# Block and slot numbers of layers 0 and 1: one 32-bit table entry per pair in place of packed bytes

**Trace summary.** One profiled execution on the slowest core, in us unless ns is written; L12 is line 12 of the kernel. 1 busy time (PEld: TensorE's weight loads), 2 busy tenths in 40 slices (PEclk: granted clock), 3 DMA queues, 4 the chain that ended last, 5 costly groups with the idle time before them and its releaser, 6 DMA issues. The chain is left out here.

```text
span 9801.8 us, 196934 instructions
## 1 busy us (share of the span) xinstructions
PE 6000.1 (61%) x30633; PEld 4594.0 (47%) x30634; DVE 4737.8 (48%) x17867; ACT 1328.7 (14%) x5707; POOL 6265.7 (64%) x6531
## 2 busy tenths in 40 slices
PE   5777777777776666666663466666666444444443
PEld 3555555555554444444442455666665222222222
DVE  5444444444444444444446455555555344444445
ACT  1000000000000000000001344444443000000000
POOL 2666666666336666666662677777775677777772
PEclk6555555555565555555555788888888555555555
DMA  3222222222122222222222222222222212111122
GB/s 118 56 54 54 53 54 54 54 53 54 43 60 55 54 54 53 54 53 53 53 53 52 65 67 67 68 67 67 68 67 72 59 52 52 52 53 53 53 53 73
DMA packets 417438, 575.70 MB, mean 59 GB/s; under 512 B 128187, under 2 KB 304989, under 8 KB 416609
## 3 DMA queue, kind: packets, MB, share of 16 engines
q0 software_dynamic: 208192, 443.77, 18.4%
q10 hardware_dynamic: 135531, 79.84, 2.8%
q1 hardware_dynamic: 73590, 50.89, 1.9%
HBM read 541.00 MB, written 33.06 MB: 59 GB/s over the span
## 5 line engine op out<-in xcount | busy, mean ns | idle before, releaser
L864 POOL DMA_INDIRECT rows<-table_rows,src_all x3224 | 3063.9, 950 | 1346.5 <-issue 936.2
L864 POOL DMA_INDIRECT rows<-table,src_all x1612 | 1538.2, 954 | 928.6 <-issue 446.6
L864 POOL DMA_INDIRECT rows<-x,src_all x1612 | 1569.0, 973 | 491.1 <-issue 491.1
L896 DVE TENSOR_TENSOR acc<-acc,out 128x129 f32 (+2 forms) x6012 | 1688.0, 281 | 167.7 <-DVE acc L896 1.1
L2096 PE MATMUL out<-rows,S 128*32 x4008 | 920.5, 409 | 1110.9 <-SPq L883 1085.0
L2096 PEld LDWEIGHTS out<-rows,S 128*32 128x32 f32 x4008 | 565.7, 157 | 1465.7 <-issue 1343.5
L1803 PE MATMUL per_base<-S,still 128*128 128x128 f32 x4016 | 681.9, 323 | 756.5 <-issue 411.8
L1030 PE MATMUL out<-rows,S 128*128 x4008 | 1044.2, 442 | 124.5 <-issue 116.7
L1484 PE MATMUL out<-rows,S 128*64 x4008 | 990.3, 428 | 124.6 <-issue 124.6
L1803 PEld LDWEIGHTS per_base<-S,still 128*128 128x128 f32 x4016 | 598.1, 228 | 821.3 <-issue 670.2
L1030 PEld LDWEIGHTS out<-rows,S 128*128 128x128 f32 x4008 | 897.6, 329 | 165.9 <-issue 165.9
(11 more groups left out here) (311 smaller groups left out, 5784.1 us busy)
## 6 DMA issues: line engine op xcount, KB each, us to landing
rows<-table_rows,src_all POOLq DMA_INDIRECT x3224
types<-types_tiled ACTq DMA_DIRECT2D x506, 64.0 KB
l_rel_rows<-rel_tiled ACTq DMA_DIRECT2D x1010, 32.0 KB, 1.8
rows<-table,src_all POOLq DMA_INDIRECT x1612
rows<-x,src_all POOLq DMA_INDIRECT x1612
x<-x_all SPq DMA_DIRECT2D x14, 448.0 KB, 2.7
table<-acc ACTq DMA_DIRECT2D x7, 476.0 KB, 3.2
table_rows<-table ACTq DMA_DIRECT2D x7, 476.0 KB, 3.2
```

The lines of the kernel that those rows point to most:

```text
L864: pool.indirect_dma_start(out=rows[:, t % RING, :], out_offset=None, in_=table[:, :], in_offset=bass.IndirectOffsetOnAxis(ap=sh.src_all[:, ...
L896: ins = v.tensor_tensor(to, to, out[0:rows, m % 2, u, 0:width], ALU.add)
```

**Starting point.**

- median of three runs: 9805.43 us (9802.24 to 9813.48)
- the profiled execution: its time, its span: 9803.59 us, 9801.8 us
- instructions in the span: 196,934
- TensorE matmul / weight load busy: 6000.1 us (61%) / 4594.0 us (47%)
- VectorE busy: 4737.8 us (48%)
- GpSimd busy: 6265.7 us (64%)
- granted TensorE clock, mean: 0.588 of full speed
- granted TensorE clock, 1000 to 2500 us (layer 0) and 2900 to 5000 us (layer 1): 0.50 and 0.50

**Computes.**

```python
# layer 0
e = concat([h[src], h[dst]]); a_k = exp(relu(e @ W_att_k + b_att_k))        # k = 1, 2, 3
att_k = segment_sum(a_k, dst)
m = mean_k(a_k / att_k[dst]) * relu(relu(relu(h[src] @ W1) @ W2) @ W3)
h_neigh = segment_sum(m, dst) / max(deg, 1)
# layer 1
h = x @ W_proj.T
scores = leaky_relu((h @ w_edge[:d])[src] + (h @ w_edge[d:])[dst], 0.2)
agg = segment_sum(h[src] * softmax_by_dst(scores), dst)
```

**Change tried.** The setup writes two more tables to DRAM, the block and the slot of every pair as 32-bit integers. Layers 0 and 1 bring them into one partition at their beginning. Their `Table` objects then load sixteen registers at a time, one for each pair of four groups, where they loaded four registers of four bytes each, and hand a register's value on as it is, where they shifted and masked a byte out of a word. `Needs`, the table of gathers to wait for, is as before, and so are layers 2 and 3.

```diff
@@ setup @@
-            sp.wait_ge(rows_ok, 4)
-            for of, dram in ((win_t, win_dram), (slot_t, slot_dram), (block_t, block_dram)):
-                sp.dma_start(dram.rearrange("(a b) -> a b", b=P), of[:]).then_inc(rows_out, 16)
+            sp.wait_ge(rows_ok, 5)
+            for of, dram in ((win_t[:], win_dram), (slot_t[:], slot_dram), (block_t[:], block_dram),
+                             (win_i, sh.win_wide), (slot_i, sh.slot_wide)):
+                sp.dma_start(dram.rearrange("(a b) -> a b", b=P), of).then_inc(rows_out, 16)
...
+            v.tensor_copy(win_i, ps_win).then_inc(rows_ok, 1)
@@ class Table @@
-        self.per_word = 4 if row.dtype == U8 else 2
+        self.per_word = {U8: 4, U16: 2, I32: 1}[row.dtype]
         self.words = 4 * GRP // self.per_word
...
+        if self.per_word == 1:
+            return [self.eng.snap(r, min_val=0, max_val=self.high) for r in regs]
         words = [self.eng.snap(r) for r in regs]
         return [within(self.nc, (words[u // self.per_word] >> bits * (u % self.per_word)) & ((1 << bits) - 1),
                        0, self.high) for u in range(GRP)]
...
+class WideRows:
+    def __init__(self, sb, sem, name):
+        self.win, self.slot = sb(f"{name}_win_wide", [1, TCOLS], I32), sb(f"{name}_slot_wide", [1, TCOLS], I32)
+        self.landed = sem(f"{name}_wide_in")
+
+    def load(self, sp, sh):
+        for to, of in ((self.win, sh.win_wide), (self.slot, sh.slot_wide)):
+            sp.dma_start(to[:], of.rearrange("(a b) -> a b", a=1)).then_inc(self.landed, 16)
@@ layer 0 (layer 1 alike) @@
+        wide = WideRows(sb, sem, "l0")
...
         def _(sp):
+            wide.load(sp, sh)
             pace_gathers(sp, sh, 0, summed, slot_free, rows_ready)
...
         def _(pe):
-            slots, windows = slots_of(pe, nc, sh, "l0pe", ahead=True), windows_of(pe, nc, sh, "l0pe")
-            needs = Needs(pe, nc, "l0pe_need", sh.need_all)
+            slots = slots_of(pe, nc, sh, "l0pe", wide.slot, ahead=True)
+            windows, needs = windows_of(pe, nc, sh, "l0pe", wide.win), Needs(pe, nc, "l0pe_need", sh.need_all)
+            pe.wait_ge(wide.landed, 32)
...
         def _(v):
-            windows = windows_of(v, nc, sh, "l0")
+            windows = windows_of(v, nc, sh, "l0", wide.win)
+            v.wait_ge(wide.landed, 32)
```

More of the change, by code:

```diff
@@ L282, in build_tiles_and_tables @@
         assert homes["scratch"][1] <= SCRATCH and homes["acc"][1] <= WINDOWS * AROW
+        win_i = carve("scratch", [CHUNKS, P], I32)
+        assert homes["scratch"][1] <= SCRATCH
         win_t, slot_t = sb("win_t", [CHUNKS, P], U8), sb("slot_t", [CHUNKS, P], U8)
@@ L343, in _ @@
                          src[E - LAST:E].rearrange("(a b) -> a b", a=1)).then_inc(src_in, 16)
-            sp.wait_ge(rows_ok, 4)
-            for of, dram in ((win_t, win_dram), (slot_t, slot_dram), (block_t, block_dram)):
-                sp.dma_start(dram.rearrange("(a b) -> a b", b=P), of[:]).then_inc(rows_out, 16)
+            sp.wait_ge(rows_ok, 5)
+            for of, dram in ((win_t[:], win_dram), (slot_t[:], slot_dram), (block_t[:], block_dram),
+                             (win_i, sh.win_wide), (slot_i, sh.slot_wide)):
+                sp.dma_start(dram.rearrange("(a b) -> a b", b=P), of).then_inc(rows_out, 16)
             sp.dma_start(need_dram.rearrange("(a b) -> a b", b=P // GRP), need_t[:]).then_inc(rows_out, 16)
-            sp.wait_ge(rows_out, 64)
+            sp.wait_ge(rows_out, 96)
             for to, dram in ((sh.win_all, win_dram), (sh.slot_all, slot_dram), (sh.need_all, need_dram),
@@ L838, in of, with windows_of, slots_of @@
         return self.eng.to_reg(need)
[L841 to L846, removed]
+def windows_of(eng, nc, sh, name, row=None):
+    return Table(eng, nc, f"{name}_window", sh.win_all if row is None else row, WINDOWS - 1)
+def slots_of(eng, nc, sh, name, row=None, ahead=False):
+    return Table(eng, nc, f"{name}_slot", sh.slot_all if row is None else row, RING - 1, ahead)
+class WideRows:
[5 more added lines that the diff above has]
+            sp.dma_start(to[:], of.rearrange("(a b) -> a b", a=1)).then_inc(self.landed, 16)
 def gathered_count(layer, g):
@@ L1411, in softmax_edges @@
         rel = RelRows(sb, sem, "l1")
+        wide = WideRows(sb, sem, "l1")
         turned = Turned(sb, "l1", None, sh, rel, z_mm, hotT_ok)
@@ L1450, in _ @@
         def _(pe):
-            slots, windows = slots_of(pe, nc, sh, "l1pe", ahead=True), windows_of(pe, nc, sh, "l1pe")
-            needs = Needs(pe, nc, "l1pe_need", sh.need_all)
+            slots = slots_of(pe, nc, sh, "l1pe", wide.slot, ahead=True)
+            windows, needs = windows_of(pe, nc, sh, "l1pe", wide.win), Needs(pe, nc, "l1pe_need", sh.need_all)
+            pe.wait_ge(wide.landed, 32)
             def terms(i, m):
@@ L1489, in _ @@
         def _(v):
-            windows = windows_of(v, nc, sh, "l1")
+            windows = windows_of(v, nc, sh, "l1", wide.win)
+            v.wait_ge(wide.landed, 32)
             def scores(i, m):
@@ L2295, in build @@
         need_dram, block_dram = dram("need_dram", (TCOLS // GRP,), U16), dram("block_dram", (TCOLS,), U16)
+        sh.win_wide, sh.slot_wide = dram("win_wide", (TCOLS,), I32), dram("slot_wide", (TCOLS,), I32)
         sh.type_rows, sh.rel_rows = dram("types_tiled", (TCOLS, P)), dram("rel_tiled", (TCOLS, P), BF16)
```

**Estimate beforehand.** The prediction took TensorE's sequencer issue to bound layers 0 and 1; 1.05 us saved less 0.35 and 0.35 us a group over 1,002 groups, 350 us less plus 5 us, gave 9460 us, between 9180 and 9880 us.

**After the run.** The kernel now needs 7.6% less time.

| | before | after |
|---|---|---|
| median of four runs | 9803.83 us (9799.52 to 9813.48) | 9061.2 us (9058.05 to 9067.46) |
| ratio, 95% interval | 1 | 0.9242 (0.9226 to 0.9258) |
| instructions in the span | 196,934 | 169,606 |
| layer 0: start of the first and of the last matmul of the products | 212.6 and 2617.9 us | 211.8 and 2257.0 us |
| layer 1: the same | 2843.2 and 5254.1 us | 2481.5 and 4515.6 us |

The kernel is 743 us faster. The two layers account for all but a few microseconds of it: 2405 to 2045 us, and 2411 to 2034 us, together 737 us. The first product of layer 0 starts 0.8 us earlier than before, so the longer setup costs nothing that can be seen.

What follows compares the result with a forecast made beforehand.

Steps and rivals of the forecast that it cites:

- The limit before: Layers 0 and 1: TensorE's sequencer issue, not its array, sets the time, a `terms` matmul every 0.33 us; VectorE has idle time.
- the price of what goes: TensorE, layers 0 and 1: shift and mask together 0.1 us of the 0.33 us pitch, about 1.05 us a group, partly hidden.
- The costs: TensorE: nine more register copies, 0.35 us a group; 24 more words at 0.06 us, 1.4 us in four groups.
- The sum: Layers 0 and 1: 1.05 - 0.35 - 0.35 = 0.35 us a group, 1,002 groups, 350 us less, plus 5 us setup.
- The floor: GpSimd's gathers at 1.21 us each, 1,944 us a layer, so at most 860 us could be had.
- The way to a slower kernel: TensorE: 0.12 us a word, copies costing as much as shifts, 0.5 us more every four groups, about 9930 us; slower 0.23.
- The clock: The clock stays at its 0.50.

**Why the prediction was wrong.**

The main cause of the 743 us: TensorE's sequencer no longer executes 21 shifts and masks a group in layers 0 and 1, and each of them took 0.093 us of its time (12,024 more masks lengthened the kernel before by 1123 us). That freed more time than GpSimd's gathers let the layers use. So the change took the layers from a limit of issue (4.8 us a group) to the limit of the gathers (4.1 us a group), and the gathers set the time now: with a quarter of them left out, the changed kernel takes 328 us less.

**The limit before was named rightly.** The prediction said that layers 0 and 1 were held by what TensorE's sequencer issues, and that VectorE had time to spare. With the wide tables on TensorE alone the kernel took 9061.6 us, the whole gain; with a quarter of the gathers left out of the kernel before it took 9803.8 us, as with all of them.

**The step that failed is the price of what goes.** The prediction put a shift and a mask together at 0.1 us of the 0.33 us between two matmuls, and so the removal at 1.05 us a group. The pair costs 0.19 us: one more mask at each unpacking on TensorE lengthened the kernel by 1123 us, 0.093 us for each instruction. The same price can be read in the trace of before, in the first matmuls of a group with a load:

```profile
1513.06 0.18 PE L1014 MATMUL zps<-picks,l_hotT 32*128 x1 [1.31 <-issue]
1513.29 0.19 PE L1016 MATMUL zps<-rows,ident_bf 128*128 x1
1513.61 0.18 PE L1014 MATMUL zps<-picks,l_hotT 32*128 x1
1513.94 0.19 PE L1016 MATMUL zps<-rows,ident_bf 128*128 x1
```

The second follows after 0.23 us: it uses the first byte of a word, which needs a mask and no shift. The next ones, with both, follow after 0.32 and 0.33 us; after the change, with neither, the mean is 0.13 us. Each instruction more is about 0.1 us more. Removed were 21 instructions a group (twelve masks and nine shifts), 1.96 us of issue. The prediction also thought that part of this was hidden under the products on the array. A third of the added masks stood there, and they were not free: were they, the other two thirds would have cost 0.14 us each, more than the 0.09 us that one mask adds between two matmuls of `terms` (0.33 to 0.42 us).

**The costs were about right.** The prediction had 0.35 us a group for nine more register copies, and 0.35 us (1.4 us in four groups) for 24 more words to load. With the wide tables kept and the unpacking put back, the kernel took 10419 us, 610 us more than before, 0.61 us a group. The traces give about 0.20 us for the copies and 0.41 us for the loads. A word was put at 0.06 us, and the records give 0.064 us: sixteen words take 1.105 us, four take 0.332 us.

**The sum, done again.** 1.96 - 0.61 = 1.35 us a group, over 1,002 groups some 1350 us less. The gathers come first in stopping it: the changed kernel with all of them takes 9061 us, and with a quarter left out 8733 us, 1071 us below the kernel before. The rest, some 280 us, fits two other things. TensorE's own pace is 3.52 us a group (three groups of 2.90 us, in which its matmuls stand back to back, and one of 5.39 us with the loads), where 4.80 - 1.35 would be 3.45 us; that is an estimate of 70 us. And in the run without that quarter TensorE waits 204.5 us for VectorE's one-hots, once in four groups, behind VectorE's own load of sixteen words.

**The floor was seen, but taken for out of reach, and it was put too low.** The prediction put GpSimd's floor at 1.21 us a gather and so the most that could be had at 860 us; its likeliest case stopped at 350 us, and its range at 620 us. The gathers run at 1.27 us each after the change (1,178 in 1500 us without a wait for a slot), 1,612 of them some 2050 us a layer, and the layers now last 2045 and 2034 us. The 0.06 us between the two numbers, over 3,224 gathers, are some 200 us. Most of it lay in the reading: 1.21 us came from taking 16.8 us of waits off a stretch of 100 us with 69 gathers. In that stretch GpSimd's busy time and issue, 65.9 and 19.3 us, make 1.23 us a gather, and where gathers of the kernel before follow each other without a wait they start 1.25 us apart (at 1499.21, 1500.46 and 1501.71 us). The rest is mainly that a gather got longer, 969 ns in the mean of 500 to 2000 us where it was 954 ns; why stays open.

**The way to a slower kernel did not come.** The prediction's strongest case for it asked for 0.12 us a word and copies as dear as shifts. A word is half of that; a shift or mask costs 0.093 us, and the copies some 0.20 us a group, about 0.02 us for each of the nine. The clock stayed at 0.50 in both layers, as said (0.50 from 1000 to 2000 us and from 3000 to 4300 us after).

**What to carry to other kernels.**

Where matmuls of one engine stand further apart than they last and the idle time is put down to issue, count the register instructions between them, and price one by comparing pitches with one more or one less of it (here 0.33, 0.23 and 0.13 us), not by its record alone. A value that is used many times is worth unpacking once in a table, even if the table's load grows: here 2.42 us of loading and copying in four groups bought off 84 instructions at 0.093 us. Work out the next engine's floor from a long stretch, or from instructions that follow each other without a wait, and where a correctly priced gain exceeds it, forecast the floor.

**What the runs showed of the hardware.**

- A shift or mask on TensorE's sequencer (ALU_OP) has a record of 36 ns and costs 93 ns. The Trainium skill, page "Perfetto Trace Analysis", section "Sequencer-only Instruction (DRAIN, etc)", says that the profiler reports the execution of such an instruction alone, and that its fetch and decode lie ahead of the recorded start. The two numbers here agree with that; how the 57 ns between them are shared was not tried.
- Neighbouring register instructions are fused in places (FUSED_REGOPS): four copies in one record of 95 ns on TensorE and 120 ns on VectorE, the address arithmetic of a matmul in one of 46 or 60 ns. The shifts and the masks had records of their own.
- A register load from the tables takes 0.332 us for four words and 1.105 us for sixteen on TensorE, 0.344 and 1.098 us on VectorE: 0.064 us a word on TensorE and 0.063 us on VectorE, and under 0.1 us beside it. That does not hold for every load: the two-word load of `Needs` on TensorE has a record of 0.54 us, longer than that of four words, and ScalarE's load of four words of slots in layer 2 has one of 0.75 us; why stays open.
